# A two-layer graph attention network on one core: late elu and a late layer norm moved across two stage boundaries

**Profile.** The page is one execution under the profiler, slowest core; times in us unless marked ns, Lnnn a source line. Parts: engine busy times, 40 slices in busy tenths (PEclk is TensorE's granted clock), DMA queues, the critical chain, the costliest instruction groups (busy, mean ns, idle before and its releaser), DMA issues. The chain is left out here.

```text
span 1944.2 us, 30898 instructions
## 1 busy us (share of the span) xinstructions
PE 1848.0 (95%) x11497; PEld 1783.2 (92%) x11497; DVE 1445.9 (74%) x2468; ACT 1033.4 (53%) x1634; POOL 140.8 (7%) x139
## 2 busy tenths in 40 slices
PE   6999899999999999997999999989999999999998
PEld 5777789998999999997999899989999999999998
DVE  7787669998889988983545549557888886356766
ACT  4666622126798898874211232257788875232633
POOL 5011022111000000000011111100000000000000
PEclk9999989999999999998999999999999999999999
DMA  4122144455284444537654476482342406545302
GB/s 125 53 61 67 27 143 124 124 137 137 72 203 103 106 105 102 134 71 188 191 172 143 134 197 184 132 224 75 113 141 66 138 27 179 168 122 129 101 17 80
DMA packets 179273, 234.13 MB, mean 120 GB/s; under 512 B 75943, under 2 KB 151655, under 8 KB 178889
## 3 DMA queue, kind: packets, MB, share of 16 engines
q1 hardware_dynamic: 170407, 202.98, 38.6%
q0 software_dynamic: 7984, 27.24, 4.8%
q10 hardware_dynamic: 748, 2.10, 0.4%
HBM read 167.27 MB, written 65.00 MB: 119 GB/s over the span
## 5 line engine op out<-in xcount | busy, mean ns | idle before, releaser
L1692 PE MATMUL p_o<-p_hi,h_parts 125*128 125x416 f32 (+1 forms) x960 | 282.6, 355 | 8.8 <-DVE z L1611 6.2
L1118 PE MATMUL p_o<-first_room,p 125*125 125x193 f32 x1200 | 201.7, 329 | 5.7 <-ACT res L1000 2.9
L1118 PEld LDWEIGHTS p_o<-first_room,p 125*125 125x125 f32 x1200 | 197.0, 189 | 7.1 <-issue 6.7
L1118 PE MATMUL p_o<-h_in,p 125*125 125x193 f32 x1200 | 199.8, 329 | 2.8 <-ACT res L1000 2.8
L1118 PEld LDWEIGHTS p_o<-h_in,p 125*125 125x125 f32 x1200 | 197.6, 189 | 4.3 <-issue 3.0
L1692 PEld LDWEIGHTS p_o<-p_hi,h_parts 125*128 125x128 f32 x960 | 181.6, 189 | 14.9 <-DVE z L1611 10.2
L761 DVE CUSTOM_DVE_ANT_0 max_junk<-src_row,G 125x1250 bf16<-125x1250 f32 x120 | 184.9, 1612 | 3.2 <-ACT src_row L799 1.6
L865 PE MATMUL p_h<-pw_hi,x1T 128*125 128x384 f32 x720 | 187.1, 341 | 0.0
L1068 DVE TENSOR_TENSOR e<-e 125x1250 f32<-125x1250 f32 x120 | 174.3, 1452 | 17.2 <-ACT e L1030 17.1
L1073 DVE SCALAR_TENSOR_TENSOR p<-e,CT 125x1250 f32<-125x1250 f32 x120 | 175.3, 1461 | 4.6 <-PE p_o L1118 0.4
L1408 PE MATMUL p_h<-pw_hi,x2T 128*125 128x256 f32 (+1 forms) x960 | 173.7, 283 | 0.0
(11 more groups left out here) (270 smaller groups left out, 3920.0 us busy)
## 6 DMA issues: line engine op xcount, KB each, us to landing
f_raw<-turned SPq DMA_DIRECT2D x40, 500.0 KB, 9.0
h_parts<-h_rows SPq DMA_DIRECT2D x40, 448.0 KB
turned<-tail_room SPq DMA_DIRECT2D x18, 625.0 KB, 7.3
G<-turned SPq DMA_DIRECT2D x20, 562.5 KB
h_rows<-tail_room SPq DMA_DIRECT2D x22, 424.4 KB
h_rows<-h_out SPq DMA_DIRECT2D x16, 560.0 KB
h_rows<-tail_room SPq DMA_DIRECT2D x14, 560.0 KB
first_room<-in_w_gat POOLq DMA_DIRECT2D x36, 192.0 KB, 2.7
```

Source lines behind the costliest of these rows:

```text
L1118: last = nc.tensor.matmul(p_o[:, b, n * 256:n * 256 + C0 + 1], p[:, g % RING, d * T:(d + 1) * T], h_in[hh][:, s, 0:C0 + 1], start=(s == 0 ...
L1692: last = nc.tensor.matmul(p_o[:, bank(n, c), 0:w], h[:, s, kind, cols].bitcast(F32R), pp[:, g % RING, 0:w], start=(s == 0 and j == 0), sto ...
```

**Timings so far.**

| | before |
|---|---|
| median of 3 (lowest, highest) | 1948.07 us (1946.56, 1950.36) |
| profiled execution: its time, its span | 1945.85 us, 1944.2 us |
| TensorE matmul busy | 1848.0 us, 95% |
| VectorE busy | 1445.9 us, 74% |
| ScalarE busy | 1033.4 us, 53% |
| mean granted TensorE clock | 0.984 |
| DMA moved | 234.13 MB, mean 120 GB/s |

**Reference program.**

```python
def _gat_layer(x, src, dst, W, a_src, a_dst, b, heads, d_out, concat):
    h = (x @ W).reshape(N, heads, d_out)
    as_n = jnp.einsum('nhd,hd->nh', h, a_src)
    ad_n = jnp.einsum('nhd,hd->nh', h, a_dst)
    e = jax.nn.leaky_relu(as_n[src] + ad_n[dst], NEG_SLOPE)
    ...
    alpha = ex / (denom[dst] + 1e-16)
    out = jax.ops.segment_sum(alpha[:, :, None] * h[src], dst, num_segments=N)
    ...
h = _gat_layer(x, src, dst, W1, a1_src, a1_dst, b1, HEADS, HID, True)
h = jax.nn.elu(h)
out = _gat_layer(h, src, dst, W2, a2_src, a2_dst, b2, 1, OUT_DIM, False)
...
x = _layernorm(x + _L0_gnn_ref(x, edge_index, ...), axis=-1)
x = _layernorm(x + _L1_gnn_ref(x, edge_index, ...), axis=-1)
```

**Modification.** Two pieces of work cross a stage boundary. (1) The last x2 tile is no longer normalized and stored in `project_out_layer0`; `project_layer1` does it, with statistics at its start, the rest of the steps on VectorE and ScalarE after the first turned tile, and the store ahead of the later loads. It also turns two tiles instead of four before its first product, and rounds the second weight unit after the fifth product tile. (2) Elu and stores of the last end leave `aggregate_layer1`; its `z` is put into the room of the x2 ring, and `project_out_layer1` does elu in two pairs of chunks between its roundings of activations and weights, and the four stores after the load of the fourth piece. The dummy matmuls at the two ends go from 28 to 5 and from 40 to 14.

```diff
@@ project_layer1
-    TURNED_FIRST = X2_KEPT
+    TURNED_FIRST = 2
+        x2_last = core.x2_ring[:, (NT - 1) % X2_KEPT, :]
@@ sync
-            for i in range(X2_KEPT, NT):
+            for i in range(X2_KEPT, X2_KEPT + MORE):
+                load_x(i)
+            sp.wait_ge(normed, 1)
+            dma_in_two(sp, rows_of(x2_rows)[:, NT - 1, :], x2_last, core.x2_stored[(NT - 1) % X2_KEPT])
+            for i in range(X2_KEPT + MORE, NT):
                 load_x(i)
@@ scalar
             for i in range(TURNED_FIRST):
                 round_x(i)
-            round_w(1)
+            act.wait_ge(var_done, 1)
+            a.activation(root[:], var[:], ACT.Sqrt).then_inc(root_done, 1)
+            act.wait_ge(ln_steps, 5)
+            a.activation(x2_last, x2_last, ACT.Identity, scale=better[:], bias=shift[:]).then_inc(normed, 1)
             for n in range(TILES):
...
+                if n == 4:
+                    round_w(1)
@@ vector
+            def normalization_begins():
+                for part in range(2):
+                    last = v.bn_stats(stats[:, part, :], x2_last[:, part * (D // 2):(part + 1) * (D // 2)])
+                last.then_inc(stats_done, 1)
+
+            def normalization_goes_on():
+
+                dve.wait_ge(stats_done, 1)
+                v.bn_aggr(moments[:], stats[:]).then_inc(moments_done, 1)
...
+            normalization_begins()
+            dve.wait_ge(w_rounded, 1)
+            v.tensor_tensor(w_lo[:, 0, :, 0:HALF1], unit(0), w_hi[:, 0, :, 0:HALF1].bitcast(F32), ALU.subtract).then_inc(w_split, 1)
             for i in range(TURNED_FIRST):
                 rest_of_x(i)
                 if i == 0:
-                    dve.wait_ge(w_rounded, 1)
-                    v.tensor_tensor(w_lo[:, 0, :, 0:HALF1], unit(0), w_hi[:, 0, :, 0:HALF1].bitcast(F32), ALU.subtract).then_inc(w_split, 1)
+                    normalization_goes_on()
@@ tensor
             def turn_x(i):
+                if i == X2_KEPT - 1:
+                    pe.wait_ge(normed, 1)
@@ aggregate_layer1
+        def place(n):
+
+            return last_third(core) if n == ENDS - 1 else z[:, n % 2]
@@ sync
-            for c in range(CW):
-                store(ENDS - 1, c)
@@ scalar
-            for c in range(CW):
-                elu_exp(ENDS - 1, c)
@@ vector
             for c in range(CW):
                 leave(ENDS - 1, c)
-            for c in range(CW):
-                elu(ENDS - 1, c)
@@ tensor
-            keep_busy(nc, core.ident, p_o[:, bank(ENDS - 2, CW - 1), 0:128], 40)
+            keep_busy(nc, core.ident, p_o[:, bank(ENDS - 2, CW - 1), 0:128], 14)
@@ project_out_layer0
-            for t in range(NT - 3, NT):
+            for t in range(NT - 3, NT - 1):
                 store(t)
@@ scalar
-            normalization(NT - 1)
@@ vector, leave
+                if t == NT - 1:
+                    return
@@ tensor
-            keep_busy(nc, core.ident, p_y[:, NT % 2, 0, 0:128], 28)
+            keep_busy(nc, core.ident, p_y[:, NT % 2, 0, 0:128], 5)
@@ project_out_layer1
@@ sync
             for m in range(3, 2 * ALL):
+                if m == 12:
+                    for of_chunk in stored[1]:
+                        sp.wait_ge(of_chunk, 16 * (THIRDS // 2))
                 load_f(m)
+                if m == 3:
+                    for c in range(CL):
+                        sp.wait_ge(out_ready, c + 1)
+                        sp.dma_start(turned_rows[(H1 - 1) * CL + c, :, at:], late_f[:, c, :]).then_inc(stored[1][c], 16)
@@ scalar
+            def elu_exp(c):
+                o = late_f[:, c, :]
+                a.activation(o, late[:, c, :], ACT.Relu, bias=core.b1_minus[:, H1 - 1, c:c + 1], scale=-1.0).then_inc(elu_low, 1)
+                act.wait_ge(elu_low, c + 1)
+                a.activation(o, o, ACT.Exp, scale=-1.0).then_inc(elu_exped, 1)
+                act.wait_ge(elu_exped, c + 1)
+                a.activation(o, o, ACT.Copy, bias=-1.0).then_inc(elu_less, 1)
...
                 round_f(first + 1)
+                if half == 0:
+                    for c in range(2):
+                        elu_exp(c)
                 for part in range(4, 6):
                     round_w(half, part)
+                if half == 0:
+                    for c in range(2, CL):
+                        elu_exp(c)
                 round_f(first + 2)
@@ vector
+            def elu(c):
+                dve.wait_ge(elu_less, c + 1)
+                v.scalar_tensor_tensor(late_f[:, c, :], late[:, c, :], core.b1_col[:, H1 - 1, c:c + 1], late_f[:, c, :],
+                                       ALU.add, ALU.max).then_inc(out_ready, 1)
...
                 rest_of_f(first + 1)
+                if half == 0:
+                    for c in range(2):
+                        elu(c)
                 for part in range(4, 6):
                     rest_of_w(half, part)
+                if half == 0:
+                    for c in range(2, CL):
+                        elu(c)
                 rest_of_f(first + 2)
```

More of the change, by code:

```diff
@@ L542, in first_uv_of_layer1 @@
 def first_uv_of_layer1(core):
-    return core.x2_ring[:].rearrange("p r d -> p (r d)")[:, 0:2 * N].rearrange("p (a n) -> p a n", a=2)
+    return core.x2_ring.rearrange("p r d -> p (r d)")[:, 0:2 * N].rearrange("p (a n) -> p a n", a=2)
 def h1_last_part(core):
@@ L1162, in project_layer1 @@
         tmp2 = sb("tmp2", [T, heads, NT], F32)
+        stats = sb("stats", [T, 2, 6], F32)
+        moments = sb("ln_moments", [T, 2], F32)
+        var, root, inv, square, better, shift = (sb(f"ln_{n}", [T, 1], F32) for n in ("var", "root", "inv", "square", "better", "shift"))
         table_ahead = sb("exp_of_one", [T, 1], F32)
@@ L1191, in project_layer1 @@
         uv_stored = sem("uv_stored")
+        stats_done = sem("stats_done")
+        moments_done = sem("moments_done")
+        var_done = sem("var_done")
+        root_done = sem("root_done")
+        ln_steps = sem("ln_steps")
+        normed = sem("normed")
         TURNS = ((0, 4), (4, 2))
+        x2_last = core.x2_ring[:, (NT - 1) % X2_KEPT, :]
         def unit(q):
@@ L1348, in spread @@
                 v.scalar_tensor_tensor(v_col[:, 0:heads, :], score[:, 1], SLOPE, tmp2[:], ALU.mult, ALU.subtract).then_inc(max_steps, 1)
+            def normalization_begins():
[5 more added lines that the diff above has]
+                v.bn_aggr(moments[:], stats[:]).then_inc(moments_done, 1)
+                dve.wait_ge(moments_done, 1)
+                v.tensor_scalar(var[:], moments[:, 1:2], EPS, None, ALU.add).then_inc(var_done, 1)
+                dve.wait_ge(root_done, 1)
+                v.reciprocal(inv[:], root[:]).then_inc(ln_steps, 1)
+                dve.wait_ge(ln_steps, 1)
+                v.tensor_tensor(square[:], inv[:], inv[:], ALU.mult).then_inc(ln_steps, 1)
+                dve.wait_ge(ln_steps, 2)
+                v.scalar_tensor_tensor(square[:], square[:], -0.5, var[:], ALU.mult, ALU.mult).then_inc(ln_steps, 1)
+                dve.wait_ge(ln_steps, 3)
+                v.scalar_tensor_tensor(better[:], square[:], 1.5, inv[:], ALU.add, ALU.mult).then_inc(ln_steps, 1)
+                dve.wait_ge(ln_steps, 4)
+                v.scalar_tensor_tensor(shift[:], moments[:, 0:1], -1.0, better[:], ALU.mult, ALU.mult).then_inc(ln_steps, 1)
+            normalization_begins()
+            dve.wait_ge(w_rounded, 1)
+            v.tensor_tensor(w_lo[:, 0, :, 0:HALF1], unit(0), w_hi[:, 0, :, 0:HALF1].bitcast(F32), ALU.subtract).then_inc(w_split, 1)
             for i in range(TURNED_FIRST):
@@ L1445, in aggregate_layer1 @@
         sums = sb("sums", [128, 2, W], F32)
-        b_col = sb("b_col", [128, H1, CW], F32)
-        b_minus = sb("b_minus", [128, H1, CW], F32)
+        b_col, b_minus = core.b1_col, core.b1_minus
         z = sb("z", [128, 2, CW, W], F32)
-        out_f = core.tail_room[:].rearrange("p (a c n) -> p a c n", a=2, c=CW)
+        out_f = turned_thirds(core)
         p_o = pb("p_o", [128, 8, 512])
@@ L1555, in elu_exp @@
                     act.wait_ge(stored[n % 2][c], 16 * (n // 2))
-                a.activation(o, z[:, n % 2, c, 0:w], ACT.Relu, bias=b_minus[:, i, c:c + 1], scale=-1.0).then_inc(elu_low, 1)
+                a.activation(o, place(n)[:, c, 0:w], ACT.Relu, bias=b_minus[:, i, c:c + 1], scale=-1.0).then_inc(elu_low, 1)
                 act.wait_ge(elu_low, k)
@@ L1610, in leave @@
                     dve.wait_ge(p_used, (n + 1) * NT)
-                v.tensor_tensor(z[:, n % 2, c, 0:w], p_o[:, bank(n, c), 0:w], sums[:, 1, 0:w], ALU.mult).then_inc(left, 1)
+                v.tensor_tensor(place(n)[:, c, 0:w], p_o[:, bank(n, c), 0:w], sums[:, 1, 0:w], ALU.mult).then_inc(left, 1)
             def elu(n, c):
@@ L1617, in elu @@
                 dve.wait_ge(elu_less, n * CW + c + 1)
-                v.scalar_tensor_tensor(o, z[:, n % 2, c, 0:w], b_col[:, i, c:c + 1], o, ALU.add, ALU.max).then_inc(out_ready, 1)
```

(28 more changed lines are left out.)

**After the run.** The kernel needs nearly the same time, 0.21% less.

The changed kernel takes 1943.04 us (median of 11 executions, 1941.13 to 1946.72) beside 1948.07 us for the kernel before in the same runs: ratio 0.9979, 95% interval 0.9969 to 0.9989, a gain of about 4 to 5 us. The ratios in this document are taken over all executions of both kernels and need not equal the quotient of the two medians. The forecast was 1939.6 us, a gain of 8.5. A second measurement on another chip gave 1945.01 beside 1947.5 us, ratio 0.9988 (0.9975 to 1.0002), an interval that includes no gain.

A forecast was written before the change was run, and what follows sets the result against it. TensorE, busy 95% of the span, was taken as the bound, so its return to work after each hand-over counts. Terms -4.3 - 0.8 - 3.4 = -8.5 us gave 1939.6 us, range 1935.5 to 1944.5.

The forecast's parts named there:

- the first hand-over: From the projection of block 0 to `project_layer1`: minus 4.3 us for ending earlier, minus 0.8 us for two tiles turned first.
- the earlier start: First hand-over: without statistics, scaling and store of the last x2 tile, the stage ends near 1094.4, not 1098.87: minus 4.3 us.
- turning two tiles first: Start of `project_layer1`: first product some 2.4 us sooner, but two tiles between products at about 0.8 us each: minus 0.8 us.
- the moved normalization: Start of `project_layer1`: the normalization of the last x2 tile fits beside the first products; no cost was given.
- a way to the other side: Both starts: clock falls to half and late stores delay activation loads, ending near 1953 us; 0.03 chance of over 0.2% slower.
- The second hand-over: From the aggregation to `project_out_layer1`: minus 6.1 us for removing the tail, 2.7 us back behind TensorE, net minus 3.4.
- The 6.9 us of elu on ScalarE: Second hand-over: four elu chunks ahead of the third piece's rounding; less 4.20 us waited, 2.7 us come out behind TensorE.
- nothing more back and nothing more lost: After the second hand-over: rounding of the next piece and load of later ones shift equally, so no further change.

**Why the prediction had the direction but not the size.**

**What was right.** The forecast was a gain of 8.5 us (1939.6 us); measured were 5.0 us by the medians (1943.04 beside 1948.07), about 4 us by the ratio (0.9979 with 0.9969 to 0.9989), and 2.5 us on a second chip, where the interval (0.9975 to 1.0002) includes no gain. The direction held in the first measurement, and the time lay in the range of 1935.5 to 1944.5, but the gain was only about half of the forecast there, and less on the second chip. That the total came near the range's upper end is in part luck, for two steps missed in opposite directions: of the 5.1 us to be won at the first hand-over 1.9 were lost instead, and at the second 5.4 us were won in the traces where 3.4 were forecast.

**The main cause of the shortfall: a step that was passed over.** The forecast priced the hand-over from the projection of block 0 to `project_layer1` at -4.3 us for the earlier start and -0.8 us for turning two tiles first, and said that the moved normalization fitted beside the first products. It put at nothing, without naming it, the moved rounding of the second weight unit. That unit lies in the room into which the 3 MB mask is loaded, so the rounding, now 24.5 us behind the last product of the projection instead of 15.4, made the mask load later by the same 9.1 us (at 1123.77), 0.8 us ahead of the first stores of h instead of 11.8. The stores, ready at 1121.55, were held back 3.0 us behind this load in SyncE's program. ScalarE then waited 11.0 us for these stores instead of 2.6, TensorE stopped for 4.3 us, and ran some 4 us at a lower mean clock behind it. From the last product of the projection to the start of the aggregation the changed kernel needed 194.5 us instead of 192.7: 1.9 us lost where 5.1 were to be won. Moving nothing but this rounding in the kernel before cost 9 us (1955.86 beside 1946.51 us, ratio 1.0054 with 1.0035 to 1.0073). With the rounding put back, the changed kernel took 1939.54 us beside 1946.51 and this stretch 188.7 us, 4.0 of the 5.1 us. With the rounding left late and only the mask load put behind the stores it took 1939.85 us, against 1945.01 us for the changed kernel on the same chip, which shows that the order of the issues does it and not the rounding work. How much of it is the 3.0 us of holding back and how much the 3 MB ahead of the stores was not separated.

**The balance of that stretch**, from the two traces: the first product came 7.1 us sooner, 4.5 for the start of the stage and 2.6 for turning fewer tiles. (The forecast had 4.3 and 2.4; its own two times, 1098.87 and 1094.4, are 4.5 us apart.) Against it stand these terms: two tiles turned between products, 0.8 us each, 1.6 back, as forecast; the first products at the lower clock for longer, (1 - 0.50) x 2.6 + (1 - 0.61) x 2 = 2.1 us lost instead of 0.8, so 1.3 back; TensorE's two stops, 4.3 back; the clock behind the stop, (1 - 0.52) x 2 + (1 - 0.62) x 2 = 1.7 back. The sum is +1.8, beside +1.9 measured. The two clock terms, the 1.3 and the 1.7, are the products that run at the chip's lower TensorE clock; they were in the prediction only as a way to the other side.

The clock falls to its lower level (granted 0.50, which is 1.2 GHz of 2.4) where TensorE has stood still or nearly so, and is back at 1.00 some microseconds after the products run again. The Trainium skill, "TensorE: Matmul & The Clock Gate", section "Part 1: The HAM clock gate", says that "the default state is throttled, and activity releases the throttle"; the trace agrees, with 0.50 in the first 2.6 us of products of this stage and 1.00 from 1107 on.

**The second hand-over**, from the aggregation to `project_out_layer1`, was priced at -6.1 + 2.7 = -3.4 us. The earlier start came out as said: the first product came 7.7 us behind the last one of the aggregation (1634.87 behind 1627.19) instead of 14.3 (1636.03 behind 1621.74), -6.6 us. The 6.9 us of elu on ScalarE, less the 4.20 us it had waited there, did come out behind TensorE: its gap grew by 2.5 us, from 0.81 to 3.30. The forecast then expected nothing more back and nothing more lost, and there two things were not seen. Behind that gap the products run at half clock:

```profile
1647.00:1649.00 2.00, 2.00 (x7) 2.00 (x8) 2.00 (x3) 1.01 (x2) 0.00 (x0) 0.50 0.43 90
1649.00:1651.00 2.00, 2.00 (x8) 2.00 (x8) 0.69 (x1) 0.00 (x0) 0.00 (x0) 0.50 0.64 173
1651.00:1665.00 14.00, 14.00 (x76) 13.99 (x75) 3.56 (x6) 2.98 (x3) 0.00 (x0) 0.94 1.05 333
```

These windows of the changed kernel show (1 - 0.50) x 4 + (1 - 0.94) x 14 = 2.8 us lost. It was the dearest of five traces with this gap of 3.3 us: in the other four the ten microseconds behind it cost 1.7 us. And the kernel before had a later stop of 2.11 us (at 1664.93), for a load of activations, with a granted clock of 0.84 in the ten microseconds behind it, so 1.6 us lost, which the changed kernel, that much later with its products, does not have. Together the two take 2.11 + 1.6 - 2.8 = 0.9 us off, and -6.6 + 2.5 - 0.9 = -5.0 us is most of what was measured: the stretch from the last product of the aggregation to the start of the last stage went from 192.6 to 187.2 us, 5.4 us won. In the five traces with elu moved the stretch is 187.1 to 189.8 us, in the three without 192.6 to 194.1; the later stop is at most 1.8 us in the five, and 2.1 to 3.6 us in the three.

**What stays open.** The elu side alone took 1945.39 us beside 1946.51, ratio 0.9996 with 0.9982 to 1.0009, less than the 5 us of the traces; the x2 side alone (normalization, turning and rounding moved, elu as before) took 1952.18 us, 6 us more than before, where its stretch in the trace is only 1.9 us longer. The two differences, -1 and +6 us, do not add up to that of the whole change, -5 and -2.5 us (0.9979 and 0.9988). One profiled execution of each kernel is too little to tell why: even the part up to the last product of the projection, which the change does not touch, took 1089.0 to 1094.8 us in the eight traces. Waits for loads scatter between executions by several us (the first wait for h at the start of the aggregation was 1.0 to 7.4 us in eight traces, the later stop in `project_out_layer1` from none to 3.6 us); whether this scatter alone makes the difference was not tried. So the cause of the loss is settled, its size lies between the 5 us and the 9 us of the two comparisons, and the size of the elu side, by itself, is only bounded.

**What to carry to other kernels.**

A load that overwrites a buffer is tied to the last reader of that buffer: whoever moves the reader moves the load, and with it everything that stands behind the load in the same queue. Before a small operation is moved out of the way, follow its semaphore to the DMA that waits on it, and see which stores that somebody waits for come right behind; here 1.5 us of ScalarE work, moved by 16 us in the kernel before (31.6 us behind the last product of the projection instead of 15.4), cost 9 us. The engine that issues the load is part of the path: while it waits to issue it, everything behind in its program waits too, here 3.0 us. When work is moved beside a start, a gap of TensorE must be priced with the slow products behind it, which cost 1.7 us in four traces and 2.9 in a fifth, beside the 2.5 us by which the gap itself grew.

**What the runs showed of the hardware that was not expected.**

A store issued behind a 3 MB load in the same queue lands late: with 0.8 us between the two issues ScalarE waited 11.0 to 11.4 us for it in three traces and 13.0 in a fourth, with 8.5 us between them 5.7 us, and with 11.8 and 12.2 us 2.6 and 2.9 us. The Trainium skill, "DMA: Bandwidth & Descriptors", section "Queues, rings and completion order", says that the semaphore increment of a DMA lands only after every earlier write of the same SDMA engine; no run here shows when the single writes landed, and what the traces show fits: in the changed kernel the wait for the stores ended at 1143.09, 19.3 us behind the issue of the mask load, and the nearer the mask load stood ahead of the stores, the longer the wait.

Stops of TensorE of 3.3 to 5.7 us were followed by products at a mean granted clock of 0.50 to 0.79 in the next 2 us, in each of the ten such stops behind the projection of block 0 in these traces, while three stops of 0.8 to 1.5 us amid the products of `project_layer1` left it at 1.00. Shorter stops than 3.3 us could also be followed by the lower clock: the 2.11 us in the kernel before were, with 0.50 in the next 2 us.
